# Masked attention and a top-2 mixture of experts on one core: both phases in one program, blocks of each expert from the oldest graph on, waits by shared tokens, empty blocks on rows of their own

## Chip, cores and metric

One core of one Trainium2 chip. The metric is the device time of one execution in microseconds (us), the median of several.

## The reference

```python
# x [32, 512, 256], adj [32, 512, 512] of 0 and 1; E = 8 experts, D = 256
def gnn(x, mask):                     # one graph of 512 tokens at a time
    v, q, k = (relu(x @ W + b) for W, b in ((Wv, bv), (Wq, bq), (Wk, bk)))
    att = softmax((q @ k.T) * mask - 9e15 * (1 - mask))
    return relu((att @ v) @ Wo + bo)

def moe(tokens):                      # 16384 tokens
    probs = softmax(tokens @ router_w.T)
    rw, re = top_k(probs, 2);  rw = rw / rw.sum(-1)
    out = tokens
    for e in range(8):
        out = out + combine[:, e] * (gelu(tokens @ w1[e] + b1[e]) @ w2[e] + b2[e])
    return out                        # combine: rw at the two chosen experts, else 0

x = x + gnn(layernorm(x), adj)
x = x + moe(layernorm(x))
```

## The kernel before

The first phase goes through the 32 graphs: layer norm, attention with every float32 product made of three products of split halves, the second layer norm and the router. GpSimd scatters each token's normalized row, its number and its gates to two places in `rows_dram`, one in the region of each chosen expert, and the sum of x, attention and normalized row goes to `out_rows` as the base. At the end of that phase VectorE builds a table: for each of 135 blocks of 256 rows the first row, the expert, and whether the expert differs from the block's before. The second phase, a program block of its own, loads one block of sorted rows, transposes it, runs the expert's two layers, weighs the result, and GpSimd adds the 256 rows into `out_rows` with two indirect DMAs. Eight blocks of rows and results are buffered; a block of another expert waits until the additions before it have landed, since both may add to the same token. The experts' weights are split into two halves after the last graph, because the upper half's memory holds attention tiles until then.

Of the kernel before, what the change touches and what calls it, by code (L numbers as in the profile page):

```python
# [18 lines left out]
P = 128  # L19
F32 = mybir.dt.float32  # L20
F32R = mybir.dt.float32r
BF16 = mybir.dt.bfloat16
U32 = mybir.dt.uint32
# [10 lines left out]
def build_program(nc, x, adj, wv, bv, wk, bk, wq, bq, wo, bo, router_w, w1, b1, w2, b2, out):  # L34
# [17 lines left out]
    rows_dram = nc.dram_tensor("rows_dram", [DUMMY + BLOCK, ROW], F32, kind="Internal").ap()  # L52
# [9 lines left out]
    with ExitStack() as whole:  # L62
# [24 lines left out]
        first_row = sb(whole, "first_row", [1, H * P], I32)  # L87
        expert_of = sb(whole, "expert_of", [1, H * P], I32)
        switch = sb(whole, "switch", [1, H * P], I32)
# [15 lines left out]
        with ExitStack() as ph:  # L105
# [9 lines left out]
            id_f = sb(ph, "id_f", [P, T], F32)  # L115

# [9 lines left out]
            room = w12_hi[:].rearrange("p e m n -> p (e m) n")  # L126
            assert MAT == N and 2 * E == 2 * (2 * C + T) and 2 * C == T
            qk_hi, qk_lo, probT_hi, probT_lo = (room[:, T * i:T * (i + 1), :] for i in range(4))
# [6 lines left out]
            x1 = sb(ph, "x1", [P, T, D], F32)  # L135
# [35 lines left out]
            blocks_to = sb(ph, "blocks_to", [P, E, E], F32)  # L171
            block_no = sb(ph, "block_no", [P, 2, H], F32)
            block_at = sb(ph, "block_at", [P, H], F32)
            ended = sb(ph, "ended", [P, 2, H, E + 1], F32)
            inside = sb(ph, "inside", [P, H, E], F32)
            start_of = sb(ph, "start_of", [P, H, E], F32)
            ended_no = sb(ph, "ended_no", [P, 2, H], F32)
            switched = sb(ph, "switched", [P, H], F32)
            block_row = sb(ph, "block_row", [P, H], F32)
            block_e = sb(ph, "block_e", [P, H], F32)  # L180
            block_switch = sb(ph, "block_switch", [P, H], F32)
# [56 lines left out]
            def rows_of(q, pair):  # L238

                return 16 * 2 * T * pair + (16 * (E + 2) if q == 1 else 0)  # L240
# [16 lines left out]
            table_step = sem("table_step")  # L257
            rows_found = sem("rows_found")
# [4 lines left out]
            with nc.Block() as block:  # L263

                w_stage = {"q": prob[:, 0, :], "k": prob[:, 1, :], "v": prob[:, 2, :], "o": prob[:, 3, :]}
                bv_stage = y_sb[:, 2, :]
                b_rows = y_sb[0:E + 2, 3, :]
                w_in = {"q": wq, "k": wk, "v": wv, "o": wo}
                SMALL_LOADS = 2 + 2 + 3


                pad = rows[:, 1]

                @block.sync
                def _(sp):
                    sp.dma_start(x_norm[:], tiles(x_rows, 0)).then_inc(xnorm_loaded, 16)
                    for n in "qkvo":
                        sp.dma_start(w_stage[n].rearrange("p (c n) -> p c n", c=C),
                                     w_in[n].rearrange("(c p) n -> p c n", p=P)).then_inc(w_loaded[n], 16)
                    sp.dma_start(adj_t[:], tiles(adj_rows, 0)).then_inc(adj_loaded, 16)  # L280
                    sp.dma_start(x_res[:], tiles(x_rows, 0)).then_inc(xres_loaded, 16)
                    sp.wait_ge(xn_ready, 1)
                    sp.dma_start(x_norm[:], tiles(x_rows, 1)).then_inc(xnorm_loaded, 16)
                    for e in range(E):
                        for m, w in enumerate((w1, w2)):
                            sp.dma_start(w12_lo[:, e, m, :].bitcast(F32).rearrange("p (c n) -> p c n", c=C),
                                         w[e].rearrange("(c p) n -> p c n", p=P)).then_inc(experts_loaded, 16)
                    sp.dma_start(b2_all[:].rearrange("p e d -> p (e d)"),
                                 b2.rearrange("e d -> (e d)").partition_broadcast(P)).then_inc(experts_loaded, 16)

                    def graph(g, first=False, load_next=True, load_after=True):
                        if load_after:
                            wait_apart(sp, xn_ready, g + 2)
                            sp.dma_start(x_norm[:], tiles(x_rows, g + 2)).then_inc(xnorm_loaded, 16)
                        if load_next:
                            wait_apart(sp, masked, 4 * g + 4)
                            wait_apart(sp, negmask_ready, g + 1)
                            sp.dma_start(adj_t[:], tiles(adj_rows, g + 1)).then_inc(adj_loaded, 16)
                        if not first:
                            wait_apart(sp, x1_ready, 2 * g)  # L300
                            sp.dma_start(x_res[:], tiles(x_rows, g)).then_inc(xres_loaded, 16)
                            wait_apart(sp, base_ready, g)
                            sp.dma_start(tiles(out, g - 1), x1[:]).then_inc(base_stored, 16)

                    graph(0, first=True)
                    with sp.Fori(1, G - 2) as g:
                        graph(g)
                    graph(G - 2, load_after=False)
                    graph(G - 1, load_next=False, load_after=False)
# [4 lines left out]
                @block.gpsimd  # L314
                def _(pool):

                    pool.memset(ident[:], 0.0).then_inc(pool_step, 1)
                    pool.memset(before[:], 1.0).then_inc(pool_step, 1)
                    pool.memset(minus_half[:], -0.5).then_inc(pool_step, 1)
                    pool.wait_ge(pool_step, 3)  # L320
                    pool.affine_select(out=ident[:], in_=ident[:], compare_op=ALU.not_equal, fill=1.0, base=0,
                                       pattern=[[-1, P]], channel_multiplier=1).then_inc(ident_made, 1)

                    pool.affine_select(out=before[:], in_=before[:], compare_op=ALU.is_gt, fill=0.0, base=0,
                                       pattern=[[1, P]], channel_multiplier=-1)

                    def more_constants():
                        pool.memset(ones_bf[:], 1.0)
                        pool.iota(expert_no[:], [[1, E]], 0, 0, allow_small_or_imprecise_dtypes=True)
                        pool.iota(id_f[:], [[P, T]], 0, 1, allow_small_or_imprecise_dtypes=True)  # L330
                        pool.iota(carry[:], [[1, E]], 0, 0, allow_small_or_imprecise_dtypes=True)
                        pool.iota(block_no[:], [[-1, 2], [P, H]], 0, 1, allow_small_or_imprecise_dtypes=True)
                        pool.memset(ended[:], 1.0)
                        pool.iota(pad_id[:], [[1, T]], TOKENS, T, allow_small_or_imprecise_dtypes=True).then_inc(pool_step, 1)
                        pool.wait_ge(pool_step, 4)
                        pool.tensor_scalar(region_at[:], carry[:], float(REGION), float(BLOCK), ALU.mult, ALU.add)
                        pool.tensor_scalar(block_at[:], block_no[:, 0], -float(BLOCK), float(-DUMMY - BLOCK), ALU.mult, ALU.add)
                        pool.tensor_scalar(carry[:], carry[:], float(REGION), float(BLOCK), ALU.mult, ALU.add).then_inc(consts_made, 1)
                        pool.wait_ge(rows_zeroed, 1)
                        pool.tensor_copy(pad[:, :, ID].bitcast(U32), pad_id[:]).then_inc(pad_made, 1)  # L340

                    def store_padding():

                        pool.wait_ge(pad_made, 1)
                        pool.dma_start(tiles(out, G), pad[:, :, 0:D]).then_inc(scattered[1], 16)
                        for at in [e * REGION for e in range(E)] + [DUMMY]:
                            pool.dma_start(rows_dram[at:at + BLOCK, :].rearrange("(p t) r -> p (t r)", t=TB),
                                           pad[:, 0:TB].rearrange("p t r -> p (t r)")).then_inc(scattered[1], 16)

                    def neg_of_mask(g):  # L350

                        wait_apart(pool, adj_loaded, 16 * g + 16)
                        pool.tensor_scalar(neg_mask[:], adj_t[:], -NEG, NEG, ALU.mult, ALU.add).then_inc(negmask_ready, 1)

                    def root(n, g, read):

                        wait_apart(pool, var_ready[n], g + 1)
                        if not (isinstance(g, int) and g == 0):
                            pool.wait_ge(read, g)
# [1050 lines left out]
```

## Time and profile before

| | |
|---|---|
| time, median of 3 (lowest to highest) | 1626.83 us (1625.89 to 1629.01) |
| the profiled execution's own time | 1626.74 us |
| its span | 1625.0 us |
| TensorE busy | 1422.9 us (88%) |
| VectorE busy | 1262.3 us (78%) |
| ScalarE busy | 907.1 us (56%) |
| GpSimd busy | 1028.5 us (63%) |

Busy times leave out register, branch, semaphore and DMA-issuing instructions; shares are of the span. The first phase ends at about 1000 us of the span, the second takes the rest.

### The profile page before, as it was taken

What the parts mean: (1) busy time and instruction counts of PE and PEld (TensorE: products, weight loads), DVE (VectorE), ACT (ScalarE), POOL (GpSimd) and SP (SyncE); (2) the same over time, 40 slices, a digit from 0 to 9 for tenths busy, and PEclk for the clock granted to TensorE, in tenths of its full rate; (3) what the DMA queues carried; (4) which work ended last, traced back from release to release, by engine and by line L of the source; (5) the groups of instructions that cost most, each with busy time, mean ns of one, the idle gap of its engine ahead of it and who ended that gap; (6) DMA issues with size and microseconds to landing.
All of it is one profiled execution on the core that took longest, in us unless ns stands there. A gap on an engine that the chain in (4) does not pass through costs nothing. (4 is left out here: it accounts for less than half of the span.)

```text
span 1625.0 us, 38391 instructions
## 1 busy us (share of the span) xinstructions
PE 1422.9 (88%) x9614; PEld 1254.9 (77%) x9615; DVE 1262.3 (78%) x3716; ACT 907.1 (56%) x1922; POOL 1028.5 (63%) x943
## 2 busy tenths in 40 slices
PE   6999999999999999999999951788888888888880
PEld 5888888888888888888888840788777877887780
DVE  5788898888888988889888865577777777777770
ACT  5655555555655555555555532566666666666650
POOL 3346646556466565664655645377787878787785
PEclk9999999999999999999999985899999999999995
DMA  9233343333423333334333212587677777777764
GB/s 305 98 128 123 119 150 112 119 143 117 145 110 127 141 109 130 132 119 148 112 121 144 93 67 76 127 134 130 121 132 127 129 121 133 128 128 125 127 84 48
DMA packets 144925, 202.48 MB, mean 125 GB/s; under 512 B 13220, under 2 KB 102200, under 8 KB 144760
## 3 DMA queue, kind: packets, MB, share of 16 engines
q0 software_dynamic: 52096, 74.11, 24.3%
q1 hardware_dynamic: 92608, 127.80, 24.1%
q10 hardware_dynamic: 184, 0.15, 0.1%
q8 instruction: 15, 0.25, 0.1%
q14 instruction: 22, 0.18, 0.0%
HBM read 111.15 MB, written 90.85 MB: 124 GB/s over the span
## 5 line engine op out<-in xcount | busy, mean ns | idle before, releaser
L1170 POOL DMA_INDIRECT out_rows<-y,token x270 | 463.8, 1718 | 141.3 <-issue 69.8
L392 POOL DMA_INDIRECT rows_dram<-rows,slot x256 | 258.5, 1010 | 346.3 <-DVE slot L691 279.7
L1322 PE MATMUL bank<-xT_hi,now 128*128 128x256 f32 x540 | 164.1, 304 | 92.4 <-DVE xT_lo L1276 92.4
L1208 ACT ACTIVATE h_sb<-bank,b_all 128x256 f32<-128x256 f32 x270 | 113.2, 471 | 210.8 <-PE bank L1324 210.8
L580 DVE TENSOR_TENSOR w_hi<-bank,w_hi 128x512 fp32r<-128x512 f32 x256 | 172.1, 683 | 54.4 <-ACT bank L474 54.3
L1322 PEld LDWEIGHTS bank<-xT_hi,now 128*128 128x128 f32 x540 | 102.4, 190 | 116.4 <-issue 113.3
L1322 PE MATMUL bank<-w_hi,h_hi 128*128 x540 | 162.2, 300 | 1.3 <-issue 1.3
L1324 PE MATMUL bank<-xT_hi,now 128*128 128x256 f32 x540 | 152.8, 283 | 0.0
L1323 PE MATMUL bank<-xT_lo,now 128*128 128x256 f32 x540 | 152.5, 282 | 0.0
L1323 PE MATMUL bank<-w_lo,h_hi 128*128 x540 | 150.9, 279 | 0.0
L1324 PE MATMUL bank<-w_hi,h_lo 128*128 x540 | 150.7, 279 | 0.0
L1263 DVE TENSOR_TENSOR y<-bank,b_all 128x512 f32<-128x512 f32 x135 | 93.4, 692 | 70.1 <-issue 54.7
L503 ACT ACTIVATE prob<-prob,neg_max 128x512 f32<-128x512 f32 x128 | 92.2, 721 | 92.4 <-DVE neg_max L741 92.4
L456 ACT ACTIVATE xn<-x_norm,norm_bias,rstd 128x256 f32<-128x256 f32 x128 | 66.5, 590 | 127.6 <-POOL norm_bias L362 127.6
L1216 ACT ACTIVATE y<-y,gate 128x256 f32<-128x256 f32 x270 | 124.6, 520 | 3.0 <-DVE y L1263 3.0
L1283 DVE CAST h_hi<-h_sb 128x512 fp32r<-128x512 f32 x135 | 75.3, 558 | 56.0 <-ACT h_sb L1208 54.8
L473 ACT ACTIVATE w_hi<-bank,bias_qk 128x512 fp32r<-128x512 f32 x128 | 89.2, 697 | 35.2 <-PE bank L907 30.7
L360 POOL TENSOR_TENSOR rstd<-var_eps,minus_half 128x4 f32<-128x4 f32 x64 | 66.5, 1039 | 62.7 <-DVE var_eps L594 62.7
L905 PE MATMUL bank<-w_hi 128*128 128x512 f32 x256 | 103.0, 403 | 2.1 <-DVE w_hi L580 2.1
L905 PE MATMUL bank<-w_hi,v_hi 128*128 128x512 f32 x256 | 103.6, 405 | 0.9 <-DVE w_hi L580 0.9
L1322 PEld LDWEIGHTS bank<-w_hi,h_hi 128*128 128x128 f32 x540 | 102.0, 189 | 1.5 <-issue 1.5
L1324 PEld LDWEIGHTS bank<-xT_hi,now 128*128 128x128 f32 x540 | 102.9, 191 | 0.0
(192 smaller groups left out, 4632.3 us busy)
## 6 DMA issues: line engine op xcount, KB each, us to landing
xrow<-rows_dram SPq DMA_DIRECT2D x135, 272.0 KB, 2.8
adj_t<-in_adj SPq DMA_DIRECT2D x32, 1024.0 KB, 5.0
x_norm<-in_x SPq DMA_DIRECT2D x32, 512.0 KB, 3.2
x_res<-in_x SPq DMA_DIRECT2D x32, 512.0 KB, 3.5
out_rows<-x SPq DMA_DIRECT2D x32, 512.0 KB, 2.8
out_rows<-y,token POOLq DMA_INDIRECT x270
w_lo<-in_L_ffn_w SPq DMA_DIRECT2D x16, 256.0 KB, 6.0
rows_dram<-rows,slot POOLq DMA_INDIRECT x256, 2.4
```

The source lines that it names most:

```text
L392: pool.indirect_dma_start(rows_dram, bass.IndirectOffsetOnAxis(ap=slot[:, q, k, t:t + 1], axis=0), rows[:, q, t, :], None).then_inc(scatte ...
L473: act.activation(qk_hi[:, u, :], bank[4 + u][:], ACT.Relu, bias=bias).then_inc(qk_hi_ready, 1)
L503: act.activation(prob[:, t, :], prob[:, t, :], ACT.Exp, bias=neg_max[:, t:t + 1], scale=-1.0, accum_out=row_sum[:, t:t + 1]).then_inc(prob ...
L580: return dve.tensor_tensor(dst, src, hi.bitcast(F32), ALU.subtract)
L905: pe.matmul(dst, a_hi, b_hi, start=start, stop=False)
L1170: pool.indirect_dma_start(out, bass.IndirectOffsetOnAxis(ap=token[:, s, t:t + 1], axis=0), y[:, s, t, :], None, compute_op=ALU.add).then_i ...
L1208: i = act.activation(h_sb[:, s % HSLOTS, c, :], bank[2 + s % 2][:, c * BLOCK:(c + 1) * BLOCK], ACT.Gelu, bias=b1_all[:, bass.ds(e, 1), c:c ...
L1216: i = act.activation(y[:, s, t, :], y[:, s, t, :], ACT.Copy, scale=gate[:, s, t:t + 1])
L1263: dve.tensor_tensor(y[:, s], bank[4 + s % YBANKS][:].rearrange("p (t d) -> p t d", t=TB), b2_all[:, bass.ds(e, 1), :].to_broadcast([P, TB, ...
L1322: pe.matmul(dst, a_hi, b_hi, start=start, stop=False)
L1323: pe.matmul(dst, a_hi, b_lo, start=False, stop=False)
L1324: return pe.matmul(dst, a_lo, b_hi, start=False, stop=stop)
```

## The change

Both phases become functions that one program block calls one after the other, with semaphores in place of the border. The blocks of an expert start at the region's oldest rows (the padded one first) and end at its newest; before, they went from the newest to the oldest. A table `clash` replaces `switch`: a block waits for the additions before it only if one of the three blocks before it has another expert and the two may share tokens, told by which half of the graphs they lie in; blocks that hold nothing never wait. Empty blocks read and add into four sets of rows of their own. The first eight loads wait for all scatters only if their block reaches into the second half of the graphs. `qk_hi` and `qk_lo` get memory of their own, so that half of the weights can be split during the first phase; `x1` gets two buffers; the last base is added after the last scatter; Gelu's table is loaded ahead, and the first three blocks go in another order on three engines. Most of the diff is a new indentation; it is shown without it, cut to its core.

```diff
+    PAD_SETS = 4
+    MIDDLE = G // 2
+    FIRST_LOADS = 8
-            qk_hi, qk_lo, probT_hi, probT_lo = (room[:, T * i:T * (i + 1), :] for i in range(4))
+            EARLY_MATS = 2 * E - 2 * T
+            qk_hi = sb(ph, "qk_hi", [P, 2 * C, N], F32R)
+            qk_lo = sb(ph, "qk_lo", [P, 2 * C, N], F32R)
+            probT_hi, probT_lo = (mats_hi[:, EARLY_MATS + T * i:EARLY_MATS + T * (i + 1), :] for i in range(2))
-            x1 = sb(ph, "x1", [P, T, D], F32)
+            x1 = sb(ph, "x1", [P, 2, T, D], F32)
...
# sync_attention
+    sp.wait_ge(pad_ids_made, 1)
+    sp.wait_ge(scattered[1], rows_of(1, 0))
+    sp.dma_start(rows_dram[DUMMY:DUMMY + PAD_SETS * BLOCK, ID:ID + 1].rearrange("(c p) o -> p c o", p=P),
+                 pad_ids[:].unsqueeze(2), allow_slow_non_contiguous=True).then_inc(pad_ids_stored, 16)
-    sp.wait_ge(base_ready, G)
-    sp.dma_start(tiles(out, G - 1), x1[:]).then_inc(base_stored, 16)
-    sp.wait_ge(base_stored, 16 * G)
# gpsimd_attention
     scatter(G - 2, 0)
-    base(G - 1, 1)
     scatter(G - 1, 1)
-    for q in range(2):
-        pool.wait_ge(scattered[q], rows_of(q, G // 2))
+    base(G - 1, 1)
# scalar_attention (vector_attention has expert_lo(i - 1) at the same place)
+    act.wait_ge(experts_loaded, 16 * (2 * E + 1))
+    with act.Fori(1, EARLY_MATS + 1) as i:
+        graph(2 * i, 1, i - 1)
+        expert_hi(i - 1)
+        graph(2 * i + 1, 0, i)
+    with act.Fori(EARLY_MATS + 1, G // 2 - 1) as i:
         graph(2 * i, 1, i - 1)
         graph(2 * i + 1, 0, i)
# vector_attention, the table of blocks
+    dve.tensor_scalar(pad_at[:], pad_set[:], float(BLOCK), float(DUMMY), ALU.mult, ALU.add).then_inc(pad_set_made, 1)
-    dve.scalar_tensor_tensor(table[:, START, :], table[:, START, :], float(BLOCK), carry[:], ALU.mult, ALU.add)
+    dve.scalar_tensor_tensor(table[:, START, :], table[:, END, :], -float(BLOCK), carry[:], ALU.mult, ALU.add)
+    dve.tensor_tensor(table[:, LATER, :], table[:, START, :], middle[:], ALU.subtract)
...
+    dve.tensor_scalar(not_early[:], beyond[:, now], -float(BLOCK), None, ALU.is_gt).then_inc(rows_found, 1)
-    then(dve.tensor_tensor(switched[:], ended_no[:, 0], ended_no[:, 1], ALU.not_equal))
-    dve.scalar_tensor_tensor(block_switch[:], ended_no[:, 0], float(E), switched[:],
-                             ALU.is_equal, ALU.max).then_inc(experts_found, 1)
+    dve.scalar_tensor_tensor(near[:], back(beyond), 0.0, over_back(not_early[:]), ALU.is_lt, ALU.max)
+    then(dve.tensor_tensor(other[:], back(ended_no), over_back(ended_no[:, now]), ALU.not_equal))
+    then(dve.tensor_tensor(near[:], near[:], other[:], ALU.mult))
+    then(dve.tensor_reduce(block_clash[:], near[:].rearrange("p q h -> p h q"), AX.X, ALU.max))
+    dve.scalar_tensor_tensor(block_clash[:], ended_no[:, now], float(E), block_clash[:],
+                             ALU.is_lt, ALU.mult).then_inc(experts_found, 1)
...
-    experts(range(9, 2 * E))
+    experts(range(EARLY_MATS + 4, 2 * E))
# sync_experts
-    with nc.Block() as block:
+    sp.wait_ge(table_ready, 2)
+    sp.wait_ge(pad_ids_stored, 16)
+    sp.wait_ge(id_step, G)
     def load_rows(j, s):
+        if early(j, FIRST_LOADS):
+            for q in range(2):
+                due = sp.value_load(landed[0:1, q, bass.ds(j, 1)], min_val=rows_of(q, MIDDLE // 2), max_val=rows_of(q, G // 2))
+                wait_apart(sp, scattered[q], due)
...
     for j in range(SLOTS):
         load_rows(j, j)
+    sp.wait_ge(base_ready, G)
+    sp.dma_start(tiles(out, G - 1), x1[:, 1]).then_inc(base_stored, 16)
+    for q in range(2):
+        sp.wait_ge(scattered[q], rows_of(q, G // 2))
# gpsimd_experts
+    pool.wait_ge(table_ready, 4)
+    pool.wait_ge(base_stored, 16 * G)
     def add_rows(j, s, turn):
-            now = pool.value_load(switch[0:1, bass.ds(j, 1)], min_val=0, max_val=ADDS)
+            now = pool.value_load(clash[0:1, bass.ds(j, 1)], min_val=0, max_val=ADDS)
# scalar_experts
+    act.activation(gelu_once[:], ident[:, 0:1], ACT.Gelu)
+    act.wait_ge(table_ready, 3)
# vector_experts and tensor_experts
+    wait_ge(table_ready, 3)
+    wait_ge(experts_split, 2 * E)
# tensor_experts (the other two engines likewise)
     turn_rows(0, 0, 0)
-    layer1(0, 0)
     turn_rows(1, 1, 0)
+    layer1(0, 0)
```

## Rows read from the trace of the kernel before

**Rows 1.** The timeline between the phases (start, duration, what).

```profile
995.33 0.40 DVE L896 TENSOR_SCALAR switch<-bank 1x256 int32<-1x256 f32 x1
995.66 4.28 DVE L843 TENSOR_TENSOR w_lo<-w_lo,w_hi 128x512 fp32r<-128x512 f32 x7
...
1013.18 3.69 SPq L1140 DMA_DIRECT2D xrow<-rows_dram  x4
...
1016.02 1.12 PE L1338 MATMUL bank<-ident,xrow 128*128 128x128 f32 x4 [21.07 <-DMA xrow<-rows_dram]
```

**Rows 2.** Busy time by windows (window, length, then as its first line says).

```profile
core 0: us, PE busy (x) PEld busy (x) DVE busy (x) ACT busy (x) POOL busy (x), PEclk, DMA share, GB/s
60.00:500.00 440.00, 438.03 (x2734) 373.00 (x2733) 383.30 (x1267) 252.23 (x510) 250.01 (x292) 1.00 0.35 125
...
1600.00:1625.00 25.00, 0.00 (x0) 0.00 (x0) 0.00 (x0) 0.00 (x0) 9.38 (x6) 0.50 0.27 32
```

**Rows 3.** The line that adds into the output, 1180 to 1260 us.

```profile
engine op xcount: duration ns min/median/max, first and last start us, forms
L1170 POOL DMA_INDIRECT out_rows<-y,token x38: 1562/1722/2077, 1180.3 to 1259.6; - x38
```

More of the change, by code:

```diff
@@ new lines, in places, with places_top @@
+                def places(g):
+                    dve.wait_ge(route_step, ROUTE * g + CHOOSE + 5)
+                    dve.tensor_tensor(carry[:], carry[:], bank[2][:, T * E:(T + 1) * E], ALU.add).then_inc(ranks_read, 1)
+                    for k in range(2):
+                        i = dve.tensor_tensor(place_top[:, k], place[:], is_top[:, k], ALU.mult)
+                    i.then_inc(route_step, 1)
+                def places_top(g):
+                    dve.wait_ge(route_step, ROUTE * g + CHOOSE + 6)
+                    dve.tensor_reduce(slot_f[:], place_top[:], AX.X, ALU.add).then_inc(route_step, 1)
@@ new lines, in vector_attention, with graph, times_mask, add_mask @@
+                dve.tensor_tensor(not_after[:], expert_no[:].unsqueeze(2).to_broadcast([P, E, E]),
+                                  expert_no[:].unsqueeze(1).to_broadcast([P, E, E]), ALU.is_ge)
+                def graph(g, q, first=False, last=False, load_after=True):
+                    if not first:
+                        dve.wait_ge(probT_psum, 4 * g)
+                    dve.wait_ge(adj_loaded, 16 * g + 16)
+                    def times_mask(t):
+                        dve.wait_ge(score_psum, 4 * g + t + 1)
+                        dve.scalar_tensor_tensor(
+                            prob[:, t, :], bank[4 + t][:], -1.0, adj_t[:, t, :], ALU.mult, ALU.mult).then_inc(masked, 1)
+                    def add_mask(t):
+                        wait_apart(dve, masked, 4 * g + t + 1)
+                        dve.tensor_tensor_reduce(prob[:, t, :], prob[:, t, :], neg_mask[:, t, :], 1.0, BIG, ALU.add,
+                                                 ALU.min, neg_max[:, t:t + 1]).then_inc(shift_ready, 1)
+                    late = not early(g)
+                    times_mask(0)
+                    dve.wait_ge(negmask_ready, g + 1)
+                    if late:
+                        gate_sums(g - 2)
+                    times_mask(1)
+                    if late:
+                        chosen_sum(g - 2)
+                    add_mask(0)
+                    if late:
+                        guard_sum(g - 2)
+                    times_mask(2)
+                    if late:
+                        invert_sum(g - 2)
+                    add_mask(1)
+                    times_mask(3)
+                    add_mask(2)
+                    add_mask(3)
+                    if late:
+                        weights_and_ranks(g - 2, 1 - q)
+                    if not first:
+                        residual(g - 1, q, 0)
+                    if late:
+                        places(g - 2)
+                    if not first:
+                        residual(g - 1, q, 1)
+                    rest_of_v(g, 0)
+                    if late:
+                        places_top(g - 2)
+                    rest_of_v(g, 1)
+                    if late:
+                        slots_out(g - 2, 1 - q)
+                    for m in range(T):
+                        dve.wait_ge(probT_hi_ready, 4 * g + m + 1)
+                        lo_of(probT_lo[:, m, :], bank[4 + m][:], probT_hi[:, m, :], False).then_inc(probT_lo_ready, 1)
+                        if 1 <= m <= C and not last:
+                            xnT(g + 1, m - 1)
+                    dve.reciprocal(row_inv[:], row_sum[:]).then_inc(inv_ready, 1)
+                    if not first:
+                        stats2(g - 1, q)
+                    if load_after:
+                        stats1(g + 2)
+                    for c in range(C):
+                        dve.wait_ge(o_hi_ready, 2 * g + c + 1)
+                        lo_of(oT_lo[:, c, :], bank[c][:], oT_hi[:, c, :], False).then_inc(o_lo_ready, 1)
+                    if not last:
+                        for u in range(2 * C):
+                            if u == C and not first:
+                                for c in range(C):
+                                    route_in(g - 1, c)
+                            qk(g + 1, u)
+                    projected(g, 0)
+                    if not first and not last:
+                        route_choose(g - 1)
+                    projected(g, 1)
+                    if last:
+                        for c in range(C):
+                            route_in(g - 1, c)
@@ new lines, in vector_attention @@
+                graph(0, 1, first=True)
+                graph(1, 0)
+                with dve.Fori(1, EARLY_MATS + 1) as i:
+                    graph(2 * i, 1)
+                    expert_lo(i - 1)
+                    graph(2 * i + 1, 0)
+                assert 2 * (EARLY_MATS + 1) - 2 == MIDDLE
+                dve.wait_ge(ranks_read, MIDDLE)
+                dve.tensor_copy(middle[:], carry[:])
+                with dve.Fori(EARLY_MATS + 1, G // 2 - 1) as i:
+                    graph(2 * i, 1)
+                    graph(2 * i + 1, 0)
@@ new lines, in vector_attention, with experts @@
+                graph(G - 2, 1, load_after=False)
+                graph(G - 1, 0, last=True, load_after=False)
+                for i in range(2):
+                    residual(G - 1, 1, i)
+                stats2(G - 1, 1)
+                route_choose(G - 2)
+                def experts(some):
+                    for n in some:
+                        expert_lo(n)
+                finish_routing(G - 2, 0)
+                experts(range(EARLY_MATS, EARLY_MATS + 2))
+                for c in range(C):
+                    route_in(G - 1, c)
@@ L1049, in project @@
                             dst = bank[i2][:, j * D:(j + 1) * D]
+                            pe.matmul(dst, ones[:], bias_v[:], start=True, stop=False)
                             for c in range(C):
[L1051 to L1055 removed]
@@ new lines, in graph @@
+                    if not last:
+                        if not early(g):
+                            pe.wait_ge(ranks_read, g - 1)
+                        xnT(g + 1)
+                    pe.wait_ge(v_lo_ready, 2 * g + 2)
+                    for m in range(T):
+                        pe.wait_ge(probT_hi_ready, 4 * g + m + 1)
+                        pe.wait_ge(probT_lo_ready, 4 * g + m + 1)
+                        for c in range(C):
+                            i = split3(bank[c][:], v_hi[:, m, c * P:(c + 1) * P], v_lo[:, m, c * P:(c + 1) * P],
+                                       probT_hi[:, m, :], probT_lo[:, m, :], m == 0, m == T - 1)
+                            if m == T - 1:
+                                i.then_inc(o_psum, 1)
@@ new lines, in graph @@
+                    if last:
+                        for i2 in range(2):
+                            project(g, i2)
+                        route_in(g - 1, q)
+                        route_logitsT(g - 1)
+                        route_logits(g - 1)
+                        return
+                    pe.wait_ge(xnT_hi_ready, 2 * g + 4)
+                    pe.wait_ge(xnT_lo_ready, 2 * g + 4)
+                    for u in range(3):
+                        qk(g + 1, u)
+                    if not first:
+                        route_in(g - 1, q)
@@ new lines, in graph, with project @@
+                    qk(g + 1, 3)
+                    if not first:
+                        route_logitsT(g - 1)
+                    project(g, 0)
+                    if not first:
+                        route_logits(g - 1)
+                    project(g, 1)
+                def project(g, i2):
+                    if early(g, 1):
+                        pe.wait_ge(lo_made, 5)
+                    pe.wait_ge(o_hi_ready, 2 * g + 2)
+                    pe.wait_ge(o_lo_ready, 2 * g + 2)
+                    for j in range(2):
+                        t = 2 * i2 + j
+                        dst = bank[i2][:, j * D:(j + 1) * D]
+                        for c in range(C):
+                            i = split3(dst, oT_hi[:, c, t * P:(t + 1) * P], oT_lo[:, c, t * P:(t + 1) * P],
+                                       w_hi["o"][:, c, :], w_lo["o"][:, c, :], c == 0, c == C - 1)
+                    i.then_inc(y_psum, 1)
@@ new lines, in tensor_attention @@
+                graph(0, 1, first=True)
+                graph(1, 0)
+                with pe.Fori(1, G // 2 - 1) as i:
+                    graph(2 * i, 1)
+                    graph(2 * i + 1, 0)
+                graph(G - 2, 1)
+                graph(G - 1, 0, last=True)
+                route_ranks(G - 2)
+                pe.wait_ge(ranks_read, G - 1)
+                route_in(G - 1, 1)
+                route_logitsT(G - 1)
+                route_logits(G - 1)
+                route_ranks(G - 1)
@@ new lines, in tensor_attention @@
+                pe.wait_ge(rows_found, 1)
+                for n, found in enumerate((block_row, not_early)):
+                    for h in range(H):
+                        at = (n * H + h) * P
+                        i = pe.transpose(bank[4][0:1, at:at + P], found[:, h:h + 1], ident[:])
+                i.then_inc(rows_turned, 1)
+                pe.wait_ge(experts_found, 1)
+                for n, found in enumerate((block_e, block_clash)):
+                    for h in range(H):
+                        at = (n * H + h) * P
+                        i = pe.transpose(bank[5][0:1, at:at + P], found[:, h:h + 1], ident[:])
@@ L1081, in build_program @@
+                i.then_inc(experts_turned, 1)
         with ExitStack() as ph:
@@ new lines, in scalar_experts, with x_hi, w1_hi, hidden @@
+            def scalar_experts(act):
+                act.activation(gelu_once[:], ident[:, 0:1], ACT.Gelu)
+                act.wait_ge(table_ready, 3)
+                def x_hi(j, s):
+                    act.wait_ge(xT_psum, j + 1)
+                    if not early(j, XSLOTS):
+                        act.wait_ge(h_psum, j - XSLOTS + 1)
+                    act.copy(both(xT_hi[:, s % XSLOTS]), bank[s % 2][:]).then_inc(xT_hi_done, 1)
+                def w1_hi(j, s):
+                    e = expert(act, j)
+                    if not early(j, 2):
+                        act.wait_ge(h_psum, j - 1)
+                    act.copy(now1[:, s % 2, 0], w12_hi[:, bass.ds(e, 1), 0, :].bitcast(F32).rearrange("p o n -> p (o n)")).then_inc(now1_hi, 1)
+                def hidden(j, s):
+                    e = expert(act, j)
+                    act.wait_ge(h_psum, j + 1)
+                    if not early(j, HSLOTS):
+                        act.wait_ge(h_lo_done, j - HSLOTS + 1)
+                    for c in range(C):
+                        i = act.activation(h_sb[:, s % HSLOTS, c, :], bank[2 + s % 2][:, c * BLOCK:(c + 1) * BLOCK], ACT.Gelu,
+                                           bias=b1_all[:, bass.ds(e, 1), c:c + 1].rearrange("p o c -> p (o c)"))
+                    i.then_inc(h_ready, 1)
+                def weigh(j, s):
+                    act.wait_ge(picked, j + 1)
+                    act.wait_ge(ye_ready, j + 1)
+                    for t in range(TB):
+                        i = act.activation(y[:, s, t, :], y[:, s, t, :], ACT.Copy, scale=gate[:, s, t:t + 1])
+                    i.then_inc(y_weighed, 1)
+                def step(j, s, more=2):
+                    if more >= 2:
+                        w1_hi(j + 2, s + 2)
+                    filling = early(j, 3)
+                    if filling and j > 0:
+                        weigh(j - 1, s - 1)
+                    if more >= 1:
+                        hidden(j + 1, s + 1)
+                    if more >= 2:
+                        x_hi(j + 2, s + 2)
+                    if not filling:
+                        weigh(j - 1, (s - 1) % SLOTS)
+                w1_hi(0, 0)
+                w1_hi(1, 1)
+                x_hi(0, 0)
+                x_hi(1, 1)
+                hidden(0, 0)
+                for j in range(SLOTS + 1):
+                    step(j, j % SLOTS)
+                with act.Fori(1, LOOP) as i:
+                    for k in range(1, SLOTS + 1):
+                        step(SLOTS * i + k, k % SLOTS)
+                for j in range(SLOTS * LOOP + 1, NBLOCKS):
+                    step(j, j % SLOTS, min(2, NBLOCKS - 1 - j))
+                weigh(NBLOCKS - 1, (NBLOCKS - 1) % SLOTS)
@@ new lines, in tensor_experts, with split3, w2, turn_rows @@
+            def tensor_experts(pe):
+                pe.wait_ge(table_ready, 3)
+                pe.wait_ge(experts_split, 2 * E)
+                def split3(dst, a_hi, a_lo, b_hi, b_lo, start, stop):
+                    pe.matmul(dst, a_hi, b_hi, start=start, stop=False)
+                    pe.matmul(dst, a_hi, b_lo, start=False, stop=False)
+                    return pe.matmul(dst, a_lo, b_hi, start=False, stop=stop)
+                def w2(half, e, at):
+                    return half[:, bass.ds(e, 1), 1, at].rearrange("p o n -> p (o n)")
+                def turn_rows(j, s, turn):
+                    pe.wait_ge(xrow_loaded[s], 16 * turn + 16)
+                    if not early(j, 2):
+                        pe.wait_ge(xT_lo_done, j - 1)
+                    for c in range(C):
+                        for t in range(TB):
+                            at = (c * TB + t) * P
+                            i = pe.transpose(bank[s % 2][:, at:at + P], xrow[:, s, t, c * P:(c + 1) * P], ident[:])
+                    i.then_inc(xT_psum, 1)
+                def layer1(j, s):
+                    pe.wait_ge(now1_hi, j + 1)
+                    pe.wait_ge(now1_lo, j + 1)
+                    pe.wait_ge(xT_hi_done, j + 1)
+                    pe.wait_ge(xT_lo_done, j + 1)
+                    if not early(j, 2):
+                        pe.wait_ge(h_ready, j - 1)
+                    for h in range(C):
+                        for c in range(C):
+                            at = slice(c * D + h * P, c * D + (h + 1) * P)
+                            i = split3(bank[2 + s % 2][:, h * BLOCK:(h + 1) * BLOCK], now1[:, s % 2, 0, at], now1[:, s % 2, 1, at],
+                                       xT_hi[:, s % XSLOTS, c, :], xT_lo[:, s % XSLOTS, c, :], c == 0, c == C - 1)
+                    i.then_inc(h_psum, 1)
+                def layer2(j, s):
+                    e = expert(pe, j)
+                    pe.wait_ge(h_hi_done, j + 1)
+                    pe.wait_ge(h_lo_done, j + 1)
+                    if not early(j, YBANKS):
+                        pe.wait_ge(ye_ready, j - YBANKS + 1)
+                    for t in range(TB):
+                        for c in range(C):
+                            at = slice(c * D, (c + 1) * D)
+                            i = split3(bank[4 + s % YBANKS][:, t * D:(t + 1) * D],
+                                       h_hi[:, s % HSLOTS, c, t * P:(t + 1) * P], h_lo[:, s % HSLOTS, c, t * P:(t + 1) * P],
+                                       w2(w12_hi, e, at), w2(w12_lo, e, at), c == 0, c == C - 1)
+                    i.then_inc(ye_psum, 1)
+                def step(j, s, turn, more=2):
+                    if more >= 1:
+                        layer1(j + 1, s + 1)
+                    if more >= 2:
+                        turn_rows(j + 2, (s + 2) % SLOTS, turn + (s + 2) // SLOTS)
+                    layer2(j, s)
+                turn_rows(0, 0, 0)
+                turn_rows(1, 1, 0)
+                layer1(0, 0)
+                for j in range(SLOTS + 1):
+                    step(j, j % SLOTS, j // SLOTS)
+                with pe.Fori(1, LOOP) as i:
+                    for k in range(1, SLOTS + 1):
+                        step(SLOTS * i + k, k % SLOTS, i + k // SLOTS)
+                for j in range(SLOTS * LOOP + 1, NBLOCKS):
+                    step(j, j % SLOTS, j // SLOTS, min(2, NBLOCKS - 1 - j))
@@ new lines, in build_program, with _ @@
+        with nc.Block() as block:
+            @block.sync
+            def _(sp):
+                sync_attention(sp)
+                sync_experts(sp)
+            @block.gpsimd
+            def _(pool):
+                gpsimd_attention(pool)
+                gpsimd_experts(pool)
+            @block.scalar
+            def _(act):
+                scalar_attention(act)
+                scalar_experts(act)
+            @block.vector
+            def _(dve):
+                vector_attention(dve)
+                vector_experts(dve)
+            @block.tensor
+            def _(pe):
+                tensor_attention(pe)
+                tensor_experts(pe)
```

1573 lines of the change are left out of this document (671 added, 902 removed).

## Prediction

> The expert phase is paced by GpSimd's scattered additions into the output. One takes 1.72 us in the middle of the phase, two make a block, and 38 of them fill 80 us, 4.2 us a block [rows 3]. VectorE, ScalarE and TensorE run ahead only as far as eight buffers let them. The attention phase is bound by TensorE (438.03 of 440 us busy), so eight of the sixteen weight splittings moved into it, on ScalarE and VectorE, should cost it next to nothing [rows 2].
>
> Three things on the path change. First, the turn between the phases: the table of blocks is ready at 995.7 us, the seven splittings behind it end at 1000, but the first load of sorted rows is issued only at 1013.18 and the first transpose starts at 1016.02 [rows 1]. In one program, with four splittings behind the table, that transpose should start near 997, and the reordered filling and the earlier table load give some 2 us: about 20 us in all. Second, the waits at changes of expert go, since the last block of one expert holds the newest graphs and the first of the next the oldest; from 4.2 us a block back towards 4.1 over some 130 blocks is about 12 us. Third, the tail: after 1600 us TensorE is idle and GpSimd does six additions in 25 us because empty blocks add into the same rows one after another [rows 2]. With rows of their own they follow at the common pace, and the end comes some 25 us sooner. The sum, 1626.8 - 20 - 12 - 25, is about 1570 us.
>
> The strongest way to end slower is that additions that no longer wait disturb one another and each takes 0.3 us more (2.08 us was seen), 270 times 0.3 being 81 us, which ends at 1651 [rows 3].
>
> I forecast 1570 us, between 1550 and 1592, with chances of 0.95 for faster, 0.02 for no change and 0.03 for slower.

## The result

The changed kernel takes 1591.23 us (median of 4 runs, 1590.04 to 1591.67), before 1627.23 us on the same chip: ratio 0.9777, 95% interval 0.976 to 0.9794. It is 36 us faster. The forecast was 1570 us, so the time lies 0.8 us inside the upper end of the range that was given, and 21 us of the forecast gain are missing.

The timeline of the changed kernel between the phases answers to [rows 1] (start, duration, engine, line, what; in brackets the idle time before it and what ended it):

```profile
991.41 0.28 DVE L969 TENSOR_SCALAR clash<-bank 1x135 int32<-1x135 f32 x1
991.62 2.48 DVE L864 TENSOR_TENSOR w_lo<-w_lo,w_hi 128x512 fp32r<-128x512 f32 x4
993.14 17.25 SPq L1220 DMA_DIRECT2D xrow<-rows_dram  x8
995.96 1.09 PE L1429 MATMUL bank<-ident,xrow 128*128 128x128 f32 x4 [4.80 <-DMA xrow<-rows_dram]
998.72 2.39 POOL L409 TENSOR_TENSOR x<-x,rows 128x1024 f32<-128x1024 f32 x1
...
1010.43 0.43 SPq L1226 DMA_DIRECT2D out_rows<-x  x1
...
1015.14 1.11 POOL L1259 DMA_DIRECT2D first_count<-ident  x2 [14.03 <-DMA out_rows<-x]
1019.97 1.65 POOL L1255 DMA_INDIRECT out_rows<-y,token  x1 [3.71 <-DMA first_count<-ident]
```

The first transpose starts at 995.96 instead of 1016.02 us. But GpSimd does not come along: the last base is ready at 1001.1, its store is queued behind eight loads of rows that SyncE's queue takes 17.25 us to issue, GpSimd waits 14.03 us for that store and 3.71 more for its two first transfers, and the first addition starts at 1019.97.

The windows of the changed kernel's end, against [rows 2] (columns as in the first line):

```profile
core 0: us, PE busy (x) PEld busy (x) DVE busy (x) ACT busy (x) POOL busy (x), PEclk, DMA share, GB/s
...
1570.00:1580.00 10.00, 0.00 (x0) 0.00 (x0) 0.00 (x0) 0.00 (x0) 8.47 (x6) 0.50 0.64 74
1580.00:1589.00 9.00, 0.00 (x0) 0.00 (x0) 0.00 (x0) 0.00 (x0) 1.61 (x2) 0.50 0.23 29
```

The additions now run through the tail without waiting, 8.47 us busy of 10, yet the other engines have been idle since before 1570: GpSimd is some five additions behind.

The line that adds into the output, 1180 to 1260 us, against [rows 3]:

```profile
engine op xcount: duration ns min/median/max, first and last start us, forms
L1255 POOL DMA_INDIRECT out_rows<-y,token x39: 1548/1733/2058, 1179.5 to 1259.2; - x39
```

39 additions instead of 38 in 80 us, at a median of 1733 ns instead of 1722. The pace in the middle of the phase has hardly moved. VectorE's addition of b2 (the second layer's bias), one for each block, shows the pace of TensorE, ScalarE and VectorE; its line, first in the kernel before and then in the changed one:

```profile
L1263 DVE TENSOR_TENSOR y<-bank,b_all x135: 690/692/694, 1031.2 to 1588.1; 128x512 f32<-128x512 f32 x135
```

```profile
L1353 DVE TENSOR_TENSOR y<-bank,b_all x135: 690/692/693, 1007.6 to 1567.9; 128x512 f32<-128x512 f32 x135
```

From the first to the last block that is 556.9 us before and 560.3 us after, or 4.16 and 4.18 us a block (divided by 134). With the starts of the first transposes and the spans, each kernel's expert phase falls into three parts:

| us | before | changed |
|---|---|---|
| first transpose starts at | 1016.0 | 996.0 |
| from there to the first addition of b2 | 15.2 | 11.6 |
| first to last addition of b2 | 556.9 | 560.3 |
| from there to the end of the span | 36.9 | 20.4 |
| span | 1625.0 | 1588.3 |

### The profile page after: what moved, and what is told of

Same layout as the page of the kernel before. It is cut to its first block and busy times, and to the rows that moved or that the text cites. A ratio compares the mean times of both kernels' runs of the same rounds, so it can differ in the third digit from the quotient of the medians.

```text
span 1588.3 us, 38418 instructions
## 1 busy us (share of the span) xinstructions
PE 1424.4 (90%) x9616; PEld 1256.0 (79%) x9617; DVE 1275.1 (80%) x3730; ACT 907.3 (57%) x1923; POOL 1043.7 (66%) x950
## 5 line engine op out<-in xcount | busy, mean ns | idle before, releaser
L1255 POOL DMA_INDIRECT out_rows<-y,token x270 | 478.4, 1772 | 87.3 <-issue 59.2
L1413 PE MATMUL bank<-xT_hi,now 128*128 128x256 f32 x540 | 164.0, 304 | 89.6 <-DVE xT_lo L1366 89.6
L608 DVE TENSOR_TENSOR qk_lo<-bank,qk_hi 128x512 fp32r<-128x512 f32 x128 | 88.1, 688 | 54.2 <-ACT bank L496 54.1
L1373 DVE CAST h_hi<-h_sb 128x512 fp32r<-128x512 f32 x135 | 81.5, 603 | 54.9 <-ACT h_sb L1294 54.5
L495 ACT ACTIVATE qk_hi<-bank,bias_qk 128x512 fp32r<-128x512 f32 x128 | 89.3, 698 | 35.7 <-PE bank L979 31.4
L977 PE MATMUL bank<-qk_hi 128*128 128x512 f32 x256 | 103.5, 404 | 2.1 <-DVE qk_lo L608 2.1
L536 ACT CAST oT_hi<-bank 128x512 fp32r<-128x512 f32 x64 | 37.5, 586 | 116.8 <-PE bank L979 113.2
```

The source lines that it names most:

```text
L495: act.activation(qk_hi[:, u, :], bank[4 + u][:], ACT.Relu, bias=bias).then_inc(qk_hi_ready, 1)
L608: return dve.tensor_tensor(dst, src, hi.bitcast(F32), ALU.subtract)
L977: pe.matmul(dst, a_hi, b_hi, start=start, stop=False)
L1255: pool.indirect_dma_start(out, bass.IndirectOffsetOnAxis(ap=token[:, s, t:t + 1], axis=0), y[:, s, t, :], None, compute_op=ALU.add).then_i ...
L1413: pe.matmul(dst, a_hi, b_hi, start=start, stop=False)
```

## Experiments

Ratios are to the kernel before, timed beside each run. "Pace" is the way from VectorE's first to its last addition of b2, divided by 134; "lag" is how far the start of a block's first scattered addition stands behind VectorE's addition of b2 for it.

**One addition a block instead of two (half_adds).**

```diff
-    ADDS = 16 * TB
+    ADDS = 16
-                    for t in range(TB):
+                    for t in range(1):
                         pool.indirect_dma_start(out, bass.IndirectOffsetOnAxis(ap=token[:, s, t:t + 1], axis=0),
```

> The changed kernel with one of a block's two additions into the output left out (the second 128 rows of every block are not added). Theory: the loop TensorE, ScalarE, VectorE sets the pace of 4.19 us a block, GpSimd runs behind it. Then the pace stays between 4.0 and 4.2 us (a little under, since VectorE's copy h_hi is no longer stretched from 0.43 to 0.66 us), and what is gained comes mostly behind the last block: about 1565 us. Rival, as in the prediction: GpSimd's additions set the pace. Then half of them frees the phase, the pace falls to what TensorE alone needs, 84% of 4.19 = 3.5 us a block, and the kernel ends near 1500 us.

Measured: 1567.73 us in one run (before 1628.78), near the theory's 1565. From the source view:

```profile
L1353 DVE TENSOR_TENSOR y<-bank,b_all x135: 691/692/694, 1007.7 to 1556.5; 128x512 f32<-128x512 f32 x135
```

548.8 us, a pace of 4.10 us. With half its work GpSimd waits for the blocks, and the pace hardly falls, to 4.10 and not to the rival's 3.5: the amount of GpSimd's work does not set it. The rival, the prediction's own premise, is out. GpSimd's first addition starts as late here as in the changed kernel, at 1020.4 us, but with half the work it has caught up after a few blocks, and all copies h_hi (VectorE's copy of the hidden layer's upper half) but one take 0.43 us.

**Waits at changes of expert put back (change_waits).**

```diff
-                dve.scalar_tensor_tensor(block_clash[:], ended_no[:, now], float(E), block_clash[:],
+                dve.scalar_tensor_tensor(block_clash[:], ended_no[:, now], float(E), other[:, 0, :],
                                          ALU.is_lt, ALU.mult).then_inc(experts_found, 1)
```

> The changed kernel, but the first block of each expert again waits until all additions before it have landed (seven waits of about 3 us more than a plain addition, as before the change). Theory: the loop of the three engines sets the pace, so VectorE's last addition of b2 stays within 1.5 us of 1568 us of the span and only GpSimd's lag behind it grows, from 10.6 to 16 to 22 us: 1591 plus 6 to 11, about 1600 us. Rival: GpSimd sets the pace, each wait is paid in full, VectorE's last addition comes some 20 us later: 1612 us. If GpSimd has slack to catch up between two changes: 1591 us.

Measured: 1602.4 us, ratio 0.9836 (0.982 to 0.9852). On GpSimd seven blocks take 7.0 to 8.2 us each, start to start, and the lag is between 11 and 21 us. VectorE's last addition of b2 starts at 1575.2 us, 7 us later: neither the 1.5 us of the theory nor the 20 us of the rival. The waits of VectorE show why:

```profile
DVE token L1361 <- DMA out_rows<-y,token: 6.5, 4, 2.7
```

(us in total, times, longest.) Near a lag of 20 us the eight buffers run out, four times, and only then do the full buffers hold up the computation. The time is near that of the theory (1600 us); part of the cost sits in the loop.

**Waits of the empty blocks put back (empties_wait).**

```diff
-                                         ALU.is_lt, ALU.mult).then_inc(experts_found, 1)
+                                         ALU.is_equal, ALU.max).then_inc(experts_found, 1)
```

> The changed kernel, but the empty blocks at the end wait again until the additions before them have landed. Theory: three blocks at 6.7 us instead of 4.1, nothing else moves: 1591 + 8 = 1599 us, with VectorE's last addition of b2 at 1568 us of the span as without the waits. Rival: the tail is set by the lag that GpSimd has built up, and the waits hide in it: under 1594 us.

Measured: 1600.54 us, ratio 0.9829 (0.9812 to 0.9845). Three blocks take 6.6 to 6.7 us each on GpSimd, VectorE's last addition of b2 at 1566.9 us. As the theory said: 0.0052 of the time before, 8.5 us.

**The border between the phases put back (border_back).**

```diff
# end of sync_attention, taken out of sync_experts
+                sp.wait_ge(base_ready, G)
+                sp.dma_start(tiles(out, G - 1), x1[:, 1]).then_inc(base_stored, 16)
+                sp.wait_ge(base_stored, 16 * G)
# end of gpsimd_attention
+                for q in range(2):
+                    pool.wait_ge(scattered[q], rows_of(q, G // 2))
...
+        with nc.Block() as block:      # sync_experts, gpsimd_experts, ... moved here
```

> The changed kernel with the border between the two phases put back: two program blocks, the first ended by the landing of all scatters and of the last base. Theory: the border is most of the 20 us by which the first transpose came earlier, so that transpose moves from 996 to 1010 to 1015 us of the span; GpSimd then begins about 5 us behind the first result instead of 12 and gets some 4 us back at the end: about 1604 us. Rival: the fewer weight splittings and the later base in front of the table made most of the earlier start: transpose before 1003 us, at most 1597 us.

Measured: 1589.28 us, ratio 0.9759 (0.9743 to 0.9776). The first transpose is at 1012.5 us, 16.5 us later, as the theory said, and the kernel is not a microsecond slower. The theory missed the time (1604 us); the rival's time (at most 1597 us) came without its reason, a transpose before 1003 us. The edit also brings back the old order, in which the last base is stored ahead of the loads of rows. From the source view:

```profile
L1354 DVE TENSOR_TENSOR y<-bank,b_all x135: 691/692/694, 1023.7 to 1572.0; 128x512 f32<-128x512 f32 x135
```

The pace is 4.09 instead of 4.18 us, and the lag is 2.5 to 6 us throughout. Every copy h_hi on VectorE takes about 0.43 us here, and an addition 1.55 us in the median. In the changed kernel they are longer (below). So the distance at which GpSimd begins looked like the cause; the next two runs change it.

**The last base stored earlier (early_adds).**

```diff
-                for j in range(SLOTS):
+                for j in range(3):
                     load_rows(j, j)
                 sp.wait_ge(base_ready, G)
                 sp.dma_start(tiles(out, G - 1), x1[:, 1]).then_inc(base_stored, 16)
+                for j in range(3, SLOTS):
+                    load_rows(j, j)
...
-                pool.wait_ge(base_stored, 16 * G)       # at the start of gpsimd_experts
...
                 for q in range(2):
                     pool.wait_ge(added[q], 16)
+                pool.wait_ge(base_stored, 16 * G)
```

> The changed kernel, but the last base is stored behind the third load of rows instead of the eighth, and GpSimd counts its two first transfers before it waits for that store. The first addition into the output then starts near 1010 instead of 1020 us of the span. Theory: GpSimd keeps the distance it begins with, since its own pace of 4.19 us is no shorter than that of the loop; its lag stays near 5 us instead of 9.5 and the kernel ends 3 to 5 us sooner, about 1587 us. Rival: the lag is set by how the additions and VectorE's copies delay each other, so it grows back to 9 to 10 us within the phase: 1591 us, no change.

Measured: 1573.21 us, ratio 0.9678 (0.9662 to 0.9694), by the ratios 16 us faster than the changed kernel. Theory and rival both expected too little: not only does the lag stay at 2.5 to 6 us, the pace falls to 4.10 as well. The source view of VectorE's copy h_hi and of the addition, 1300 to 1400 us, in the changed kernel:

```profile
L1373 DVE CAST h_hi<-h_sb x24: 426/660/776, 1299.4 to 1395.9; 128x512 fp32r<-128x512 f32 x24
...
L1255 POOL DMA_INDIRECT out_rows<-y,token x49: 1548/1742/2051, 1298.8 to 1399.6; - x49
its engine sat idle before it (us, times) until:
  issue: 11.0, 36
  DMA out_rows<-y,token: 4.0, 13
```

and with the base stored earlier:

```profile
L1375 DVE CAST h_hi<-h_sb x24: 421/428/448, 1303.3 to 1397.8; 128x512 fp32r<-128x512 f32 x24
...
L1256 POOL DMA_INDIRECT out_rows<-y,token x50: 1547/1553/1807, 1299.0 to 1399.9; - x50
its engine sat idle before it (us, times) until:
  issue: 16.6, 30
  DMA out_rows<-y,token: 5.2, 17
  ACT y L1304: 2.3, 3
```

Same instructions, same sizes: the copy 428 against 660 ns, the addition 1553 against 1742 ns in the median. In the second, GpSimd waits now and then for ScalarE's weighed rows (ACT y); in the first never.

The timeline shows where they meet, in the changed kernel (a stretched copy, then a stretched addition):

```profile
1336.75 1.55 POOL L1255 DMA_INDIRECT out_rows<-y,token  x1 [0.30 <-issue]
...
1337.36 0.68 DVE L1373 CAST h_hi<-h_sb 128x512 fp32r<-128x512 f32 x1 [0.67 <-ACT h_sb L1294]
...
1338.55 0.68 DVE L1377 TENSOR_TENSOR h_lo<-h_sb,h_hi 128x512 fp32r<-128x512 f32 x1
1338.61 2.05 POOL L1255 DMA_INDIRECT out_rows<-y,token  x1 [0.31 <-issue]
```

and with the base stored earlier, where the copy begins 0.2 us into an addition and neither is stretched:

```profile
1335.98 1.55 POOL L1256 DMA_INDIRECT out_rows<-y,token  x1 [0.30 <-DMA out_rows<-y,token]
...
1336.18 0.43 DVE L1375 CAST h_hi<-h_sb 128x512 fp32r<-128x512 f32 x1
```

Behind the copy VectorE makes x_lo (xT_lo), the lower half of the next rows, for which TensorE waits. TensorE's waits for it over the expert phase, first in the changed kernel, then with the base stored earlier:

```profile
PE bank L1413 <- DVE xT_lo L1366: 89.6, 133, 1.4
```

```profile
PE bank L1415 <- DVE xT_lo L1368: 78.8, 133, 1.1
```

The 10.8 us more (us in total, times, longest) are nearly all of the 11.4 us by which the blocks take longer.

**The same with a late start of GpSimd (late_start).**

```diff
                 pool.wait_ge(base_stored, 16 * G)
+                pool.wait_ge(y_weighed, 3)
```

> The kernel whose last base is stored behind the third load, but GpSimd waits until three blocks are weighed before its first addition, so that it again begins near 1019 us of the span, some 10 us behind the first result; nothing else differs. Theory: a late start alone puts GpSimd out of step. Its additions then meet VectorE's copies h_hi, both are stretched (the copy from 0.43 to about 0.60 us, the addition from 1.57 to about 1.77), the pace goes from 4.11 to 4.19 us a block and the lag stays at 8 to 10 us to the end: 1587 to 1592 us. Rival: the start is caught up, and the gain of the earlier store came from the order of loads and stores: the lag shrinks to 4 us within some 40 blocks, copies at 0.43 us after that, 1573 to 1578 us.

Measured: 1589.4 us, ratio 0.9775 (0.9759 to 0.9792), the time of the changed kernel. The same two lines, 1300 to 1400 us:

```profile
L1376 DVE CAST h_hi<-h_sb x24: 427/606/775, 1302.3 to 1398.4; 128x512 fp32r<-128x512 f32 x24
...
L1256 POOL DMA_INDIRECT out_rows<-y,token x49: 1552/1755/2043, 1299.6 to 1399.8; - x49
```

The first addition starts at 1021.9 us, the lag stays near 11 us to the end and is never caught up, the pace is 4.15. The late start alone brings the stretched copies and additions back and costs the 16 us; the theory holds. TensorE's waits for x_lo are 85.8 us, 7.0 more than without the late start, where the blocks take 7.5 us longer.

## Why the prediction was right in direction and missed over a third of the gain

The forecast was 1570 us from three terms: 20 us at the turn between the phases, 12 us from the waits at changes of expert, 25 us in the tail. Measured: 1591 us. The premise under the second term, that GpSimd's scattered additions pace the expert phase, was wrong (2), and that term came out with the other sign (3). That the time still lies inside the forecast range of 1550 to 1592 us is partly luck. By the parts of the phase, as the traces show them (the addition of b2, the second layer's bias, is one VectorE instruction for each block):

| us | forecast | changed | changed, last base stored earlier | changed, border put back |
|---|---|---|---|---|
| start and filling of the expert phase | -20 | -23.6 | -22.6 | -7.5 |
| pace of the blocks | -12 | +3.4 | -8.1 | -8.6 |
| tail behind the last block | -25 | -16.5 | -21.4 | -21.2 |
| span against before | -57 | -36.7 | -52.1 | -37.3 |

(First row: shift of the first transpose plus that of the way to the first addition of b2; for the changed kernel 20.0 + 3.6. Second: first to last addition of b2, 556.9 before, 560.3, 548.8 and 548.3 us. Third: from there to the end, 36.9 before, 20.4, 15.5 and 15.7 us.)

1. **The turn between the phases came out as forecast, in part by luck; the filling gave somewhat more.** The first transpose of sorted rows was forecast near 997 us, from a table of blocks ready at 995.7 us, and starts at 995.96. The border between the two program blocks was the main reason, as forecast: put back alone, with its waits for landed stores and scatters, it moves the transpose to 1012.5 us, 16.5 of the 20 us. But from the table to the first transpose it takes 4.3 us, not the 1.3 us that 995.7 and 997 leave, and this is made up by a table that is ready 4.0 us earlier, at 991.7 us, which the prediction did not name. The last graph's router logits are there 2.5 us earlier (981.34 against 983.81 us), and VectorE's product for the gates takes 0.18 us instead of 2.96. In the kernel before it runs while GpSimd adds up the last base and ends 0.05 us after it; now that base comes after the scatters. Before, then changed:

```profile
986.32 2.96 DVE L653 TENSOR_TENSOR gates<-expo,chosen_bf 128x32 f32<-128x32 f32 x1
...
986.88 2.35 POOL L384 TENSOR_TENSOR x<-x,rows 128x1024 f32<-128x1024 f32 x1
```

```profile
984.04 0.18 DVE L681 TENSOR_TENSOR gates<-expo,chosen_bf 128x32 f32<-128x32 f32 x1
```

No run put the base's place back alone, so this is a reading of the two traces. The way from the first transpose to the first addition of b2 got 3.6 us shorter, where some 2 us had been forecast for the reordered filling and the earlier table load. The weight splittings moved into the attention phase cost nothing that counts, as forecast: the transposes that feed the last graph's router start at 974.18 us, before at 974.33.

2. **The premise that GpSimd's additions pace the expert phase was wrong.** 38 additions in 80 us, 4.2 us a block, were read as GpSimd's own pace. They were the pace at which blocks came: VectorE's additions of b2 in the same 80 us are 4.19 us apart. The loop TensorE (first layer), ScalarE (Gelu, upper half of the next rows), VectorE (copy, lower half), TensorE sets it: with one of a block's two additions left out of the changed kernel the pace fell only from 4.18 to 4.10 us a block, and with all additions, and GpSimd begun in time, it is 4.10 too. There two additions of 1.55 us, each with the shortest gap of 0.30 us before it, would take 3.7 us by estimate, so GpSimd has slack. Before the change the blocks took 4.16 us each, and GpSimd fell behind by 2.3 to 3.7 us at each of the seven changes of expert and made up only part of it in between: its distance behind VectorE's addition of b2 grew from 4 to 18.8 us, which eight buffers hid until the end.

3. **The term "4.2 back towards 4.1 us a block, 12 us" failed in the changed kernel, where the pace cost 3.4 us instead, and the cause is when its additions begin.** The change starts the computation 20 us earlier but GpSimd's additions only 15.6 us earlier (1020.0 against 1035.6 us): the store of the last base, for which GpSimd waits, is queued behind eight loads that are issued 2.3 to 2.7 us apart. The additions then run 9 to 10 us behind the blocks, at whatever moment GpSimd is free, instead of right behind the weighing. There they meet VectorE's work. Of its 135 copies h_hi (the upper half of the hidden layer) 85 take 0.58 to 0.78 us instead of 0.43; each of these begins 0.85 to 1.05 us ahead of the end of an addition and ends 0.26 to 0.27 us ahead of it, while copies that begin earlier in an addition keep their 0.43 us. An addition takes 1.77 us on the mean instead of 1.57, less through the copies h_hi than through the instruction two behind them: all 82 additions of about 2.05 us begin while VectorE subtracts the lower half h_lo, and none of them overlaps a copy h_hi. The copy lies in the loop, so the pace is 4.18 us, and GpSimd with its longer additions, 0.31 us apart throughout, has no slack to catch up. With the base stored behind the third load the first addition starts at 1011.1 us, none of the 135 copies is stretched, the pace is 4.10, and the kernel takes 1573.2 us (ratio 0.9678), near the 1570 forecast. Right behind the copy VectorE makes the lower half of the next rows, and TensorE's waits for it are 78.8 us over the phase there and 89.6 us in the changed kernel: 10.8 of the 11.4 us by which the blocks take longer. The granted clock is 1.00 from 1050 to 1550 us in both. With GpSimd in that kernel made to wait for the third weighed block, and nothing else changed, it takes 1589.4 us (0.9775) again. So it is GpSimd's late start that cost the missing gain, in longer blocks and a longer tail. Begun in time, the pace gives 8 us, not 12, from 4.16 to 4.10; the forecast's 4.1 stood in none of its rows. Before the change the copies were clean for the first 24 blocks; the wait at the first change of expert, at block 15, had by then raised the distance from 4.0 to 6.3 us, and from block 24 on 60 of them were stretched, to 0.57 to 0.80 us.

The Trainium skill, page "SBUF — State Buffer", section "SBUF: two separate sides", says of such pairs: "While DVE runs a 2-port perf-mode op (which fp32 SBUF→SBUF `tensor_copy` triggers), GPSIMD is locked out of the shared port pair and **cannot write the descriptors**"; its section "Who interferes with whom" adds that the one that issues first blocks the other. The trace agrees in part. The copy h_hi waits where it begins late in an addition (0.43 to 0.78 us), and of the 52 additions of 1.60 to 1.70 us in the changed kernel, where 1.55 is the shortest, 50 overlap VectorE's fp32 copy of a weight half (w_lo), which began 0.21 us ahead of them in the median. But here the measurement differs from a block for the whole instruction, and it decides: with the base stored earlier 132 of 135 copies h_hi overlap an addition and none takes over 0.51 us, and the longest additions do not meet a copy h_hi at all. That the shared port is what stretches them was not isolated, since no run gave the copy or the subtraction another form.

4. **The tail was right in kind and too large in size.** Empty blocks without waits were worth 8.5 us (with their waits put back alone 1600.5 us, ratio 0.9829), three blocks at 6.7 instead of 4.1 us. The rest of the 25 us could come only from GpSimd being close behind the last block. It was 10.6 us behind, so the tail is 20.4 us; where it begins in time, the tail is 15.5 us and the term comes to 21. The waits at changes of expert, put back alone into the changed kernel, cost 9.6 us (1602.4 us, ratio 0.9836).

5. **What made the measured 36 us.** The main cause is the waits that went, at changes of expert and at empty blocks: put back alone they cost 9.6 and 8.5 us, together half of the 36, and with the border put back, and so a start only 7.5 us earlier, the kernel takes 1589.3 us (ratio 0.9759, 0.9743 to 0.9776), no slower than the changed one (0.976 to 0.9794). One program for both phases gives 16.5 us at the start and loses them again, 12 in the pace and 5 in the tail. Only with the additions begun in time does it pay: 1589.3 against 1573.2 us, by the ratios 0.0081 or 13 us. No run put both kinds of wait back at once, and the moved splittings, the earlier table load and the new order of the first blocks were not put back at all.

The strongest way to end slower that was named, additions without waits that each take 0.3 us more, did not come: their mean went from 1.72 to 1.77 us, and with GpSimd begun in time it is 1.57 us.

## What to carry to other kernels

Before an engine is called the one that sets the pace, compare its pace with that of the engine that feeds it, block by block: equal paces and a constant distance mean that one follows the other, and only a run with its work cut tells which. When a phase is made to start earlier, follow every queue into it; here one store behind eight loads held back GpSimd and took back the whole gain of the early start. Where two engines stretch each other's instructions, the distance at which one begins can decide the pace of a whole phase, so look at the spread of one instruction's duration, not only at its mean, and at what the other engine does while the long ones run.

## What the runs showed of the hardware

The same loop of the same instructions has two lasting ways to run. In step (GpSimd 2.5 to 6 us behind the blocks) VectorE's fp32 copy of 128x512 takes 0.43 us, GpSimd's scattered addition 1.55 us in the median, a block 4.10 us. Out of step (8 to 14 us behind) more than half of the copies take 0.58 to 0.79 us, the addition up to 2.07 us, a block 4.15 to 4.18 us, and neither the changed kernel nor the one with the late start left that way in 120 blocks. A change of 9 to 11 us in the start of one engine set which of the two it was, and with it 16 us of the end.

It is not overlap alone that stretches the copy, but where in the addition it falls: copies that began more than 1.07 us ahead of an addition's recorded end were not stretched, those that began 0.85 to 1.03 us ahead of it were, in the two kernels out of step by 0.16 to 0.36 us. An addition that began while VectorE subtracted h_lo (two operands in SBUF, 0.68 us) took up to 0.5 us longer.
